# A vision tower on one core: tokens and projections as one pipeline over ten tiles, keys and queries turned by VectorE

## The chip, the cores and the metric

The kernel runs on one core of one Trainium2 chip. The metric is the device time of one execution in microseconds (us). The five engines named below are TensorE (PE in the profile, PEld for its weight loads), VectorE (DVE), ScalarE (ACT), GpSimd (POOL) and SyncE (SP), which here only issues DMAs; the row name SPq is its queue. All data is float32 unless it is called bfloat16.

## The reference

32 images of 96x96x3 become 36 patch tokens each, with two class tokens ahead: T = 38 tokens of width E = 256 per image, 1216 in all. The part that the change touches:

```python
h = layernorm(concat(cls, patches @ W + b) + pos) * gamma + beta
h = concat(cls_tok, h)                             # (32, 38, 256)
xp = silu(layernorm(h) @ W_in.T)
k, v, q = xp @ W_k.T, xp @ W_v.T, xp @ W_q.T       # as 8 heads of 32
beta = sigmoid(xp @ W_beta.T + b_beta)
S = 0                                              # 32x32 per image and head
for t in range(38):
    kn = k / (norm(k) + 1e-6)
    delta = v - S @ kn
    S = tanh(beta * S + outer(delta, kn))
    out = (S @ q) * silu(S @ q)
h = h + out @ W_out.T
h = h + layernorm(h)-fed block: attention, then a router and 8 experts
```

The recurrence over the 38 tokens is called the scan. What follows it (cell output, rotary products, attention, router, experts, combination) keeps its arithmetic.

## The kernel before, in words

A tile holds 128 rows of tokens. Tile i has 4 tokens of each of the 32 images (`STEPS` = 4); 1216 rows make nine full tiles and a tenth of 64 rows, `NT` = 10. Every stage is a block with its own program per engine, written out by hand; the order on an engine is the order of the code, and semaphores join the engines. Each stage begins when every engine has ended the one before.

**tokens_stage** (0 to 89 us). SyncE loads the patch weights, four tiles of patches, the positions of all tiles, three small tables, `ident` and then all weights. TensorE multiplies a tile by six chunks of weights (`project`, L169), turns the normalised tile (`turn`, L178) and multiplies by `W_in` in chunks of four tiles (`input_product`, L187). VectorE walks three groups of 2, 4 and 4 tiles: all sums of the group, all statistics, the inverse deviation (ScalarE takes the square root), and so on. Its first wait is for `tab_in`, which the load of `ident` completes. GpSimd adds bias and positions (L157) and then clears `kbd` and `qbd` (L159), the arrays of keys and queries by group that the scan reads: they hold every key in the 32 rows of its own group of images and zeros elsewhere. SiLU is done as a tanh on ScalarE and a product on VectorE.

**projections_stage** (89 to 192 us). A list PLAN sets one order for all engines. Keys and queries come out transposed, by groups n of 8 images (304 columns: L395 in pieces of 288 and 16), values and decays (`beta`) by tiles (L404). Squares of keys are summed by a product with a block matrix (L424), rooted by ScalarE, then `normalised` (L508 is its reciprocal over 608 columns) and the product on VectorE. `turn` on SyncE moves each group of keys and each of queries into `kbd` and `qbd` by four DMAs (L358), 32 in all. A value is split into three bfloat16 parts. Each tile's values go to `v_rows` in one DMA and its decays to `beta_rows` in four, through rings of three buffers; `biased` (L489) waits for the stores of the tile three before.

**scan_stage** (192 to 397 us). 38 steps t, each in two halves a of four images per group. In a half, TensorE subtracts what the state retrieves from the value (`values` L675, then `retrieved` L681), VectorE masks it (L660), TensorE forms the outer product (`update` L699), VectorE subtracts it from the decayed state that GpSimd made (L620, L665), and ScalarE takes the tanh (L627). `outs` (L689) are the outputs of the step before, `turn_keys` (L708) transposes the keys of the next step. ScalarE copies outputs to `o_buf` (L640), SyncE stores them (`store`, L580), waits, and loads the diagonal of them back as tokens (`load`, L585). Two halves alternate on the engines.

## Time and profile before

| | us |
|---|---|
| median of 3 runs | 924.72 (923.55 to 929.36) |
| the profiled execution | 924.69 |
| its span in the trace | 922.9 |
| around the span | 1.8 |
| tokens_stage, by the trace | 0 to 89 |
| projections_stage | 89 to 192.3 |
| scan_stage | 192.3 to 397 |
| cell output and rotary | 402 to 470 |
| attention | 480 to 594 |
| router, experts, combination | 595 to 923 |

Over the span PE is busy 73%, DVE 41%, ACT 32%, POOL 35%; the mean granted clock of TensorE is 0.861. These shares are averages over stages that have different limits. A row is read from the left: where, which engine, what operation, by which tile (out<-in), how often, and then its times. In views of windows each engine's figure is busy time within the stretch.

### The profile page before, as it was taken

The numbers are of one execution on the slowest core, as the hardware profiler recorded it, in microseconds if no ns is written. First come the engines' busy times: TensorE is split into PE (matmuls) and PEld (weight loads), VectorE is DVE, ScalarE is ACT, GpSimd is POOL, SyncE is SP. The second block draws the span as 40 slices with busy tenths as digits, with TensorE's granted clock in tenths as the row PEclk, the third lists the DMA queues.
The fourth block names the chain that finished last, engine by engine and source line by source line (L and its number), as shares of the span: only waits on it lengthen the run. The fifth ranks groups of instructions, "written<-read, shape, count | busy, mean of one in ns | idle before, by whom it ended". The sixth has DMA issues, their size and how long they took to land. (4 is left out here: it accounts for less than half of the span.)

```text
span 922.9 us, 15030 instructions
## 1 busy us (share of the span) xinstructions
PE 673.7 (73%) x5388; PEld 444.6 (48%) x5389; DVE 375.9 (41%) x743; ACT 291.1 (32%) x601; POOL 325.7 (35%) x259
## 2 busy tenths in 40 slices
PE   5374866168888888855959888550399999999940
PEld 4353542124444444443737777450267667666730
DVE  3645331526666565544455666352011111111113
ACT  0002532225555555564014544220122222222200
POOL 4500000149999898800365662005200000000026
PEclk9587967559999999977988999755599999999985
DMA  8000111389898988550000000198110011011014
GB/s 330 18 17 0 56 46 53 113 273 284 264 282 268 282 265 258 167 176 0 1 13 2 1 0 0 57 419 372 51 29 28 28 35 33 24 34 34 17 50 129
DMA packets 58337, 104.07 MB, mean 113 GB/s; under 512 B 16880, under 2 KB 46704, under 8 KB 53168
## 3 DMA queue, kind: packets, MB, share of 16 engines
q1 hardware_dynamic: 56432, 98.42, 32.5%
q0 software_dynamic: 1856, 4.98, 1.7%
q8 instruction: 32, 0.52, 0.2%
q14 instruction: 17, 0.14, 0.0%
HBM read 77.27 MB, written 23.63 MB: 109 GB/s over the span
## 5 line engine op out<-in xcount | busy, mean ns | idle before, releaser
L620 POOL TENSOR_TENSOR new_state<-beta,state 128x1024 f32<-128x1024 f32 x76 | 180.4, 2375 | 43.0 <-POOLq L56 21.7
L665 DVE TENSOR_TENSOR new_state<-new_state,ps 128x1024 f32<-128x1024 f32 x76 | 92.8, 1221 | 74.5 <-PE ps L699 73.5
L627 ACT ACTIVATE state<-new_state 128x1024 f32<-128x1024 f32 x76 | 80.3, 1056 | 80.8 <-DVE new_state L665 80.8
L1538 DVE TENSOR_TENSOR hidden<-ps,gate 128x352 f32<-128x352 f32 x52 | 27.3, 525 | 166.4 <-ACT gate L1522 166.4
L1583 POOL DMA_INDIRECT y_rows<-y_slots,slot_hi x10 | 10.0, 999 | 241.0 <-PEq L56 238.2
L1482 PE MATMUL ps<-expert_wd,hiddenT 128*128 (+1 forms) x312 | 76.8, 388 | 1.0 <-ACT hiddenT L1515 1.0
L1469 PE MATMUL ps<-expert_wg,xT_tile 128*128 x208 | 72.2, 471 | 0.6 <-ACT xT_tile L1506 0.6
L1469 PE MATMUL ps<-expert_wu,xT_tile 128*128 x208 | 71.2, 466 | 0.0
L699 PE MATMUL ps<-delta,keys_turned 32*128 32x256 f32 x608 | 56.1, 437 | 16.9 <-DVE delta L660 16.0
L1482 PEld LDWEIGHTS ps<-expert_wd,hiddenT 128*128 128x128 f32 (+1 forms) x312 | 55.2, 190 | 15.4 <-issue 9.9
L689 PE MATMUL ps<-state,queries_by_group 128*32 128x256 f32 x608 | 49.3, 397 | 11.3 <-ACT o_buf L640 10.0
L1522 ACT ACTIVATE gate<-ps 128x352 f32<-128x352 f32 x52 | 24.1, 463 | 91.2 <-PE ps L1469 91.2
L1469 PEld LDWEIGHTS ps<-expert_wu,xT_tile 128*128 128x128 f32 x208 | 40.2, 193 | 22.5 <-issue 1.0
L681 PE MATMUL ps<-state,keys_by_group 128*32 128x256 f32 x608 | 50.9, 408 | 0.0
L699 PEld LDWEIGHTS ps<-delta,keys_turned 32*128 32x128 f32 x608 | 26.2, 188 | 50.4 <-issue 47.6
L1040 POOL TENSOR_TENSOR k_masked<-k_rot,head_mask_t 128x304 f32<-128x304 f32 x64 | 50.2, 814 | 0.0
L1469 PEld LDWEIGHTS ps<-expert_wg,xT_tile 128*128 128x128 f32 x208 | 38.6, 196 | 18.5 <-issue 2.7
L1513 ACT ACTIVATE hiddenT<-ps 128x640 f32<-128x640 f32 x26 | 18.3, 703 | 79.0 <-PE ps L1460 79.0
L708 PE MATMUL ps<-ident,keys_by_group 128*32 128x128 f32 x608 | 27.1, 300 | 19.4 <-PEq L56 19.4
L660 DVE TENSOR_TENSOR delta<-ps,same_head 128x256 f32<-128x256 f32 x76 | 32.0, 421 | 19.7 <-PE ps L681 18.5
L1447 PE MATMUL ps<-ident,x_tile 128*128 128x128 f32 x52 | 10.2, 279 | 38.2 <-DMA x_tile<-x_slots 38.2
L169 PE MATMUL ps<-tok_w,beta 128*128 128x256 f32 x120 | 31.0, 425 | 6.2 <-DMA beta<-in_xT 6.2
(212 smaller groups left out, 1106.8 us busy)
## 6 DMA issues: line engine op xcount, KB each, us to landing
beta<-beta_rows SPq DMA_DIRECT2D x38, 1024.0 KB, 8.6
o_full<-o_buf SPq DMA_DIRECT2D x38, 256.0 KB, 8.2
expert_wd<-in_wd SPq DMA_DIRECT2D x1, 6144.0 KB, 33.2
expert_wg<-in_wg SPq DMA_DIRECT2D x8, 704.0 KB
expert_wu<-in_wu SPq DMA_DIRECT2D x8, 704.0 KB
beta<-in_xT SPq DMA_DIRECT2D x10, 384.0 KB, 5.1
x_slots<-empty_slot SPq DMA_DIRECT2D x1, 3328.0 KB, 11.9
x_tile<-x_slots SPq DMA_DIRECT2D x26, 128.0 KB, 2.0
```

The lines of the kernel that those rows point to most:

```text
L169: mm = pe.matmul(ps[:, PROJ + i % 4, 0:E], xt[i % RING][:, c, :], w[:, c, :], start=(c == 0), stop=(c == DC - 1))
L620: pool.tensor_tensor(Tb[a][:], beta[t % AHEAD][:, HALF * W * a:HALF * W * (a + 1)], S[a][:], ALU.mult).then_inc(t_ready[a], 1)
L627: act.activation(S[a][:], Tb[a][:], ACT.Tanh).then_inc(s_ready[a], 1)
L660: dve.tensor_tensor(blocks(D[a][:]), blocks(ps[:, R + a, 0:W]), mask[:].rearrange("q (h i) -> q h i", i=1).broadcast_to([P, NH_CELL, NCELL ...
L665: dve.tensor_tensor(tb, tb, ps[:, U:U + HALF, W * a:W * a + W], ALU.subtract).then_inc(a_ready[a], 1)
L681: mm = pe.matmul(ps[32 * b:32 * b + 32, R + a, 0:W], columns(kbd, t, HALF * a + b), S[a][:, W * b:W * b + W], start=False, stop=True)
L689: mm = pe.matmul(ps[32 * b:32 * b + 32, O, W * a:W * a + W], columns(qbd, t, HALF * a + b), S[a][:, W * b:W * b + W], start=True, stop=True)
L699: mm = pe.matmul(ps[:, U + b, W * a:W * a + W], kts[rows, t % 2, a, :], D[a][rows, :], start=True, stop=True)
L1040: mul = pool.tensor_tensor(km[:, s, c, k], keys.broadcast_to([P, HG, T]), mask.broadcast_to([P, HG, T]), ALU.mult)
L1469: mm = pe.matmul(ps[:, bank + k, 0:HALF], xT[:, s, i * P:(i + 1) * P], w[:, ds(e, 1), i, k * HALF:(k + 1) * HALF].rearrange("q a n -> q (a ...
L1482: mm = pe.matmul(ps[:, Y, 0:E], hT[0:w, 1 - s, j, :], wd[0:w, ds(e, 1), j, :].rearrange("q a n -> q (a n)"), start=(j == 0), stop=(j == FULL))
L1538: dve.tensor_tensor(h[:, s, k * HALF:(k + 1) * HALF], ps[:, U + k, 0:HALF], g[:, s, k * HALF:(k + 1) * HALF], ALU.mult).then_inc(h_ready, 1)
```

## The change

Both front stages become one, **front_stage**, over ten tiles of 128 rows each. The tenth tile now has the same form: half of its rows are spare, and they are carried through the whole kernel.

- TensorE runs one round per tile: the patch product of tile i, the turn of i-1, keys and queries of i-2 (one product with both weights), the input product of i-1, values and decays of i-2. Keys and queries come out by tokens, not transposed.
- VectorE runs tile by tile with the statistics of one tile in a chain. It sums squares of keys per head by a reduction, divides the key by its norm, and turns keys and queries by 32x32 blocks (`transpose`, L294 and L305). ScalarE writes each turned tile into `kbd` or `qbd` by four copies (`blocks`), each scaled by a mask column `own` that is one in its own group's rows and zero elsewhere; so the arrays need no clearing, and the 32 DMAs are gone. `kbd` and `qbd` are now laid out so that the 32 columns of one matmul are contiguous.
- Inverse deviations and key norms are powers on GpSimd, which also takes the second half of the sigmoid and the third part of the value. SiLU is one function of ScalarE.
- Decays of a tile are stored in one DMA. SyncE first clears the spare rows of `o_full` in 1 MB from the zeroed states and waits for it. It loads the operands of steps 0 and 1 of the scan after tile 1 is stored. `ident` is now behind 2112 KB of loads (weights, one tile, small tables); before it was behind 4416 KB.
- In the scan `values` is one matmul of 96 rows, where it was four of 12; `turn_keys` is two transposes, where it was eight matmuls. An output step is stored in two DMAs; outputs are loaded back every fourth step by four DMAs, where each step had one, and SyncE waits for stores only then. Ring sizes and the dependencies of the state are kept.
- Small: ScalarE copies an attention tile in two pieces, where it took three; spare rows of tile ten get slots of their own in `x_slots` and `y_slots`, and 256 of the latter's rows are cleared; the last output store is two DMAs.

```diff
-def tokens_stage(nc, d, ps, h_all, xpT, ident, wi, wts_in, later, kbd, qbd, beta_ring, S, o_all, zeroed):
-def projections_stage(nc, ps, xpT, wt, wts_in, kbd, qbd, v_rows, beta_rows, vrow, beta, S, zeroed, row_in,
...
+def front_stage(nc, d, ps, h_all, ident, later, kbd, qbd, v_rows, beta_rows, o_full, vrow, beta, S, zeroed, row_in,
...
+                sp.dma_start(beta_rows[tokens].rearrange("t i e -> i t e"), vb[:, s]).then_inc(b_out[s], 16)
+                sp.wait_ge(p2_ready, i + 1)
+                sp.dma_start(v_rows[tokens].rearrange("t i a e -> i t (a e)"),
+                             parts[:, s].rearrange("p a e -> p (a e)")).then_inc(v_out[s], 16)
...
+            sp.wait_ge(zeroed, 2)
+            spare = o_full[NT - 1].rearrange("b s n e -> (b s n e)").rearrange("(k p f) -> k p f", k=2, p=P)
+            for k in range(2):
+                sp.dma_start(spare[k], S[k][:]).then_inc(spare_out, 16)
+            sp.wait_ge(spare_out, 32)
+            for i in range(NT):
+                if i + RING < NT:
+                    tile(i + RING)
+                store(i)
+                if i == 1:
...
+            for i in range(1, NT + 2):
+                if i < NT:
+                    tokens(i)
...
+                if i >= 2:
+                    keys_queries(i - 2)
+                if i - 1 < NT:
+                    cell_input(i - 1)
+                if i >= 2:
+                    values(i - 2)
...
+                dve.wait_ge(sq_ready, i + 1)
+                dve.tensor_reduce(ss[:, s], sq[:, s].rearrange("p (h j) -> p h j", h=NH_CELL), AX.X, ALU.add).then_inc(ss_ready, 1)
+                if i >= 2:
+                    dve.wait_ge(q_out, i - 1)
+                dve.transpose(qT[:, s], ps[:, KQ + s, E:]).then_inc(qt_ready, 1)
+                dve.wait_ge(nrm_ready, i + 1)
+                dve.reciprocal(kr[:, s, 1], kr[:, s, 0]).then_inc(rn_ready, 1)
+                dve.wait_ge(rn_ready, i + 1)
+                per_head = kr[:, s, 1].rearrange("p (h a) -> p h a", a=1).broadcast_to([P, NH_CELL, NCELL])
+                dve.tensor_tensor(kn[:, s].rearrange("p (h j) -> p h j", h=NH_CELL),
+                                  ps[:, KQ + s, 0:E].rearrange("p (h j) -> p h j", h=NH_CELL), per_head, ALU.mult
+                                  ).then_inc(kn_ready, 1)
+                dve.wait_ge(kn_ready, i + 1)
+                if i >= 2:
+                    dve.wait_ge(k_out, i - 1)
+                dve.transpose(kT[:, s], kn[:, s]).then_inc(kt_ready, 1)
...
+            def blocks(i, src, ready, dst, done):
+                act.wait_ge(ready, i + 1)
+                steps = steps_in(i)
+                tiles = src[:, i % 2].rearrange("q (h b s) -> q s b h", h=NH_CELL, b=B8)[:, 0:steps]
+                for n in range(B4):
+                    cp = act.activation(dst[:, STEPS * i:STEPS * i + steps, :, n], tiles, ACT.Copy, scale=own[:, n:n + 1])
+                cp.then_inc(done, 1)
...
+                pool.wait_ge(mv_ready, 2 * i + k + 1)
+                pool.tensor_scalar(ve[:, s, k:k + 1], mv[:, s, k, 1:2], EPS_LN, None, ALU.add).then_inc(ve_ready, 1)
+                pool.wait_ge(ve_ready, 2 * i + k + 1)
+                pool.tensor_tensor(rs[:, s, k:k + 1], ve[:, s, k:k + 1], power[:, 0, 0:1], ALU.pow).then_inc(rs_ready, 1)
+                pool.wait_ge(ss_ready, i + 1)
+                pool.tensor_tensor(root[:, s], ss[:, s], power[:, 1], ALU.pow).then_inc(root_ready, 1)
+                pool.wait_ge(root_ready, i + 1)
+                pool.tensor_scalar(kr[:, s, 0], root[:, s], 1e-6, None, ALU.add).then_inc(nrm_ready, 1)
...
+                pool.tensor_scalar(vb[:, i % V], vb[:, i % V], 0.5, 0.5, ALU.mult, ALU.add).then_inc(b_ready, 1)
...
+                pool.tensor_tensor(parts[:, s, 2], rest[:, s], parts[:, s, 1], ALU.subtract).then_inc(p2_ready, 1)
...
+            for t in S:
+                pool.memset(t[:], 0.0).then_inc(zeroed, 1)
...
             def store(t):
+                i, s = t // STEPS, t % STEPS
                 sp.wait_ge(o_out, t + 1)
-                sp.dma_start(o_full[t].rearrange("a p e -> p a e"), obuf[:, t % 2]).then_inc(stored[t % 2], 16)
-
-            def load(t):
-                sp.wait_ge(stored[t % 2], 16 * (t // 2 + 1))
-                i, s = t // STEPS, t % STEPS
-                sp.dma_start(o_all[s:rows_in(i):steps_in(i), i].rearrange("p (h e) -> p h e", h=NH_CELL),
-                             same_head(o_full, t)).then_inc(o_in[i], 16)
+                rows = o_full[i].rearrange("(a b) s n e -> a s b n e", a=2)
+                for a in range(2):
+                    sp.dma_start(rows[a, s], obuf[:, t % 2, a]).then_inc(stored[t % 2], 16)
+
+            def load(i):
+                for s in range(2):
+                    sp.wait_ge(stored[s], 32 * len(range(s, STEPS * i + steps_in(i), 2)))
+                for n in range(B4):
+                    sp.dma_start(o_all[NCELL * n:NCELL * n + NCELL, i].rearrange("p (h e) -> p h e", h=NH_CELL),
...
-                if t >= 3:
-                    load(t - 3)
+                if t >= 3 and (t - 3) % STEPS == STEPS - 1:
+                    load((t - 3) // STEPS)
             store(T - 2)
-            load(T - 3)
+            load(NT - 2)
             store(T - 1)
-            load(T - 2)
-            load(T - 1)
+            load(NT - 1)
...
                     pe.wait_ge(row_in[t % AHEAD], 16 * (t // AHEAD + 1))
-                for b in range(HALF):
-                    mm = pe.matmul(ps[32 * b:32 * b + 32, R + a, 0:W], sel[:], vrow[t % AHEAD][:, HALF * a + b, :],
-                                   start=True, stop=False)
+                mm = pe.matmul(ps[:, R + a, 0:W], sel[:, a], vrow[t % AHEAD][:], start=True, stop=False)
...
                 for a in range(2):
-                    for b in range(HALF):
-                        mm = pe.matmul(ps[32 * b:32 * b + 32, KT, P * a:P * a + P], columns(kbd, t, HALF * a + b), ident[:],
-                                       start=True, stop=True)
+                    mm = pe.transpose(ps[:, KT, P * a:P * a + P],
+                                      kbd[:, t, HALF * a:HALF * a + HALF].rearrange("q b n h -> q (b n h)"), ident[:])
...
-                         zero[:].rearrange("q (a e) -> q a e", a=1).broadcast_to([P, TILES, E])).then_inc(emptied, 16)
-            sp.wait_ge(emptied, 16)
+            for slots, n in ((x_slots[0:TILES * P], TILES), (y_slots[TILES * P:], SLOTS // P - TILES)):
+                sp.dma_start(slots.rearrange("(n q) e -> q n e", q=P),
+                             zero[:].rearrange("q (a e) -> q a e", a=1).broadcast_to([P, n, E])).then_inc(emptied, 16)
...
-                        full = atT[:, e, 0:FULL].rearrange("q (m x) -> q m x", x=P)
-                        act.activation(full[:, :, ds((c - 2) * 2 * STEPS, 2 * STEPS)].rearrange("q m (i s) -> q m i s", i=2),
-                                       turned[:, e, :, 0:FULL // IMAGES].rearrange("q i (m s) -> q m i s", s=STEPS), ACT.Copy)
-                    rest = T - FULL // IMAGES
-                    act.activation(atT[:, :, ds((c - 2) * 2 * rest + FULL, 2 * rest)].rearrange("q e (i s) -> q e i s", i=2),
-                                   turned[:, :, :, FULL // IMAGES:T], ACT.Copy).then_inc(at_out, 1)
+                        rows = atT[:, e].rearrange("q (m x) -> q m x", x=P)[:, :, ds((c - 2) * 2 * STEPS, 2 * STEPS)]
+                        cp = act.activation(rows.rearrange("q m (i s) -> q m i s", i=2),
+                                            turned[:, e, :, 0:STEPS * NT].rearrange("q i (m s) -> q m i s", s=STEPS), ACT.Copy)
+                    cp.then_inc(at_out, 1)
...
                 sp.wait_ge(added[1], t + 1)
-                sp.dma_start(images[:, STEPS * t * E:(STEPS * t + steps_in(t)) * E].rearrange("i (t e) -> i t e", e=E),
-                             r[0:rows_in(t), t]).then_inc(stored, 16)
-            sp.wait_ge(stored, 16 * NT)
+                if t < NT - 1:
+                    sp.dma_start(images[:, STEPS * t * E:STEPS * (t + 1) * E].rearrange("i (t e) -> i t e", e=E),
+                                 r[:, t]).then_inc(stored, 16)
+                else:
+                    for s, rows in enumerate(rows_of(t)):
+                        sp.dma_start(images[:, (STEPS * t + s) * E:(STEPS * t + s + 1) * E], r[rows, t]).then_inc(stored, 16)
+            sp.wait_ge(stored, 16 * (NT - 1 + LAST))
```

TensorE before, from the fifth to the eleventh group of tokens_stage: patch products (L169), turns (L178) and input products (L187, by chunks of four tiles); the turned rows lie in a tile named beta.

```order
L178 MATMUL ps<-ident,beta 128x128 x4
L187 MATMUL ps<-zT,W_in_t 128x512 x4
L169 MATMUL ps<-tok_w,beta 128x256 x12
L178 MATMUL ps<-ident,beta 128x128 x8
L187 MATMUL ps<-zT,W_in_t 128x512 x4
L178 MATMUL ps<-ident,beta 128x128 x4
L187 MATMUL ps<-zT,W_in_t 128x192 x4
```


TensorE after, one round of the ten in front_stage:

```order
L201 MATMUL ps<-tok_w,tok_x 128x256 x6
L210 MATMUL ps<-ident,tok_z 128x128 x2
L229 MATMUL ps<-W_kq_t,xpT 128x512 x2
L219 MATMUL ps<-zT,W_in_t 128x128 x4
L238 MATMUL ps<-W_vb_t,xpT 128x512 x2
```


The three kinds of work stood in blocks of two to four tiles, with keys and values in a later stage; now each round has one tile's share of all.

VectorE before, the group of four tiles in tokens_stage, from its sums (L235) to its last statistics (L255); the normalised rows lie in the tiles named state:

```order
L235 TENSOR_TENSOR h_all<-ps,tok_pos 128x256 x4
L242 BN_STATS tok_stats<-h_all 128x6 x4
L225 BN_AGGR tok_mv<-tok_stats 128x2 x4
L227 TENSOR_SCALAR tok_ve<-tok_mv 128x4
L229 RECIPROCAL tok_rs<-tok_sd 128x4
L245 TENSOR_SCALAR state<-h_all,tok_mv,tok_rs 128x256 x4
L249 TENSOR_TENSOR state<-state,tok_gamma 128x256 x4
L252 TENSOR_TENSOR h_all<-state,tok_beta 128x256 x4
L255 BN_STATS tok_stats<-h_all 128x6 x4
```


VectorE after, in one round: statistics of tile i, in their midst the rest of a value of tile i-3 (L319), and then squares, transposes and norms of tile i-2:

```order
L268 BN_STATS tok_stats<-h_all 128x6
L270 BN_AGGR tok_mv<-tok_stats 128x2
L272 SCALAR_TENSOR_TENSOR tok_scaled<-h_all,tok_mv,tok_gamma 128x256
L319 TENSOR_TENSOR v_rest<-ps,v_parts 128x256
L279 SCALAR_TENSOR_TENSOR h_all<-tok_scaled,tok_rs,tok_beta 128x256
L282 BN_STATS tok_stats<-h_all 128x6
L286 BN_AGGR tok_mv<-tok_stats 128x2
L291 TENSOR_REDUCE k_ss<-k_squares 128x8
L294 STREAM_TRANSPOSE q_turned<-ps 128x256
L296 RECIPROCAL k_norm<-k_norm 128x8
L299 TENSOR_TENSOR k_normed<-ps,k_norm 128x256
L305 STREAM_TRANSPOSE k_turned<-k_normed 128x256
```


Each operation stood four times in a row, on independent tiles; now every one waits for the one ahead of it or for GpSimd, and the two transposes are new.

TensorE before, half a = 0 of one scan step: `retrieved`, `outs`, `update`, `values` and `turn_keys`:

```order
L681 MATMUL ps<-state,keys_by_group 32x256 x4
L689 MATMUL ps<-state,queries_by_group 32x256 x4
L699 MATMUL ps<-delta,keys_turned 128x256 x4
L675 MATMUL ps<-v_row,minus_part_rows 32x256 x4
L708 MATMUL ps<-ident,keys_by_group 32x128 x8
```


TensorE after, the same half:

```order
L611 MATMUL ps<-state,keys_by_group 32x256 x4
L619 MATMUL ps<-state,queries_by_group 32x256 x4
L629 MATMUL ps<-delta,keys_turned 128x256 x4
L606 MATMUL ps<-v_row,minus_part_rows 128x256
L637 MATMUL ps<-ident,keys_by_group 128x128 x2
```


The order is the same; `values` and `turn_keys` have three instructions where they had twelve.

## Rows read from the trace of the kernel before

**Rows 1.** Windows: length, PE, PEld, DVE, ACT, POOL busy (instructions), clock, DMA share, GB/s

```profile
0.00:38.00 38.00, 13.44 (x49) 11.18 (x51) 22.89 (x23) 1.69 (x3) 24.16 (x17) 0.79 0.54 200
38.00:89.00 51.00, 34.36 (x116) 23.55 (x116) 25.32 (x87) 8.23 (x21) 0.00 (x0) 0.79 0.06 16
89.00:193.00 104.00, 56.60 (x200) 33.98 (x200) 30.73 (x42) 33.50 (x79) 9.71 (x13) 0.74 0.25 76
193.00:212.00 19.00, 16.97 (x207) 7.63 (x199) 8.56 (x11) 7.58 (x10) 12.87 (x6) 0.65 0.98 322
212.00:262.00 50.00, 44.13 (x724) 22.64 (x728) 32.02 (x40) 28.86 (x41) 47.69 (x21) 1.00 0.89 271
```

**Rows 2.** Timeline from 14 to 37 us: start, length, engine, what

```profile
14.37 0.76 DVE L235 TENSOR_TENSOR h_all<-ps,tok_pos 128x256 f32<-128x256 f32 x2 [14.37 <-DMA ident<-in_ident]
...
21.88 14.96 DVE L227 TENSOR_SCALAR tok_ve<-tok_mv 128x2 f32<-128x2 f32 x1
28.37 8.19 POOL L159 MEMSET queries_by_group<- 128x9728 f32 x1
```

**Rows 3.** Waits of the first 193 us: total, times, longest

```profile
DVE beta L489 <- DMA beta_rows<-beta: 47.5, 7, 7.4
```

**Rows 4.** Timeline where the front hands over to the scan

```profile
181.79 6.06 SPq L358 DMA_DIRECT2D keys_by_group<-kT  x8
...
192.29 2.36 POOL L620 TENSOR_TENSOR new_state<-beta,state 128x1024 f32<-128x1024 f32 x1 [21.68 <-POOLq L56]
```

**Rows 5.** Timeline: four uncrowded stretches of TensorE between 60 and 102 us

```profile
63.61 5.34 PE L169 MATMUL ps<-tok_w,beta 128*128 128x256 f32 x24
...
68.79 0.60 PE L178 MATMUL ps<-ident,beta 128*128 128x128 f32 x4
...
86.43 1.57 PE L187 MATMUL ps<-zT,W_in_t 128*128 128x192 f32 x8 [0.42 <-ACT zT L279]
...
96.26 5.31 PE L404 MATMUL ps<-W_vb_t,xp2T 128*128 128x512 f32 x12
```

**Rows 6.** Groups by line and shape, whole span: busy us, mean ns, idle us before

```profile
L660 DVE TENSOR_TENSOR delta<-ps,same_head 128x256 f32<-128x256 f32 x76 | 32.0, 421 | 19.7 <-PE ps L681 18.5
...
L508 DVE RECIPROCAL k_norm<-k_norm 128x608 f32<-128x608 f32 x4 | 15.8, 3953 | 0.1
...
L531 POOL TENSOR_TENSOR v_parts<-beta,v_parts 128x256 bf16<-128x256 f32 x9 | 6.5, 731 | 72.3 <-ACT v_parts L455 72.3
...
L798 ACT ACTIVATE xnT<-ps,g_t 128x128 f32<-128x128 f32 x18 | 5.2, 370 | 3.0 <-PE ps L866 2.9
...
L225 DVE BATCH_NORM_AGGREGATE tok_mv<-tok_stats 128x2 f32<-128x6 f32 x20 | 2.0, 159 | 0.2
```

**Rows 7.** Timeline of one scan step in its steady part, 338 to 344 us

```profile
338.91 0.42 DVE L660 TENSOR_TENSOR delta<-ps,same_head 128x256 f32<-128x256 f32 x1
...
339.97 0.60 SPq L585 DMA_DIRECT2D xh_all<-o_full  x1
...
341.86 0.71 PE L699 MATMUL ps<-delta,keys_turned 32*128 32x256 f32 x8 [0.43 <-DVE delta L660]
...
342.63 1.22 DVE L665 TENSOR_TENSOR new_state<-new_state,ps 128x1024 f32<-128x1024 f32 x1 [0.87 <-PE ps L699]
...
343.90 0.42 DVE L660 TENSOR_TENSOR delta<-ps,same_head 128x256 f32<-128x256 f32 x1
```

**Rows 8.** From the page's costliest groups: busy us, mean ns, idle before, releaser

```profile
L620 POOL TENSOR_TENSOR new_state<-beta,state 128x1024 f32<-128x1024 f32 x76 | 180.4, 2375 | 43.0 <-POOLq L56 21.7
...
L708 PE MATMUL ps<-ident,keys_by_group 128*32 128x128 f32 x608 | 27.1, 300 | 19.4 <-PEq L56 19.4
...
L169 PE MATMUL ps<-tok_w,beta 128*128 128x256 f32 x120 | 31.0, 425 | 6.2 <-DMA beta<-in_xT 6.2
```

**Rows 9.** Waits from 250 to 470 us: ScalarE for the output store

```profile
ACT o_buf L640 <- DMA o_full<-o_buf: 11.1, 15, 1.5
```

**Rows 10.** Waits of the DMA-issuing queue, 0 to 400 us

```profile
SPq L585 <- DMA o_full<-o_buf: 79.0, 33, 4.0
```

More of the change, by code:

```diff
@@ L170, in project @@
                                    start=(c == 0), stop=(c == DC - 1))
[L171 removed]
+                mm.then_inc(xw_done, 1)
             def turn(i):
                 pe.wait_ge(z_ready, i + 1)
[L175 to L179 removed]
@@ new lines, in part1 @@
+                act.activation(parts[:, i % V, 1], rest[:, i % V], ACT.Copy).then_inc(p1_ready, 1)
+            for i in range(NT + 3):
+                if 1 <= i < NT + 1:
+                    copy_out(i - 1)
+                if i >= 3:
+                    part0(i - 3)
+                    decays(i - 3)
+                    blocks(i - 3, kT, kt_ready, kbd, k_out)
+                if 2 <= i < NT + 2:
+                    squares(i - 2)
+                if i >= 3:
+                    part1(i - 3)
+                if 1 <= i < NT + 1:
+                    silu(i - 1)
+                if i < NT:
+                    normalised(i)
+                if i == 2:
+                    act.wait_ge(wp_in, 64)
+                if 2 <= i < NT + 2:
+                    blocks(i - 2, qT, qt_ready, qbd, q_out)
@@ L526, in _ @@
             for t in S:
                 pool.memset(t[:], 0.0).then_inc(zeroed, 1)
[L528 to L539 removed]
+            pool.wait_ge(bias_in, 16)
@@ new lines, in _, with same_head @@
+            pool.wait_ge(power_ready, 2)
+            added(0)
+            for i in range(NT + 3):
+                if i + 1 < NT:
+                    added(i + 1)
+                if i < NT:
+                    deviation(i, 0)
+                    deviation(i, 1)
+                    offset(i)
+                if i >= 3:
+                    decays(i - 3)
+                    part2(i - 3)
+                if 2 <= i < NT + 2:
+                    norms(i - 2)
+def same_head(o_full, i, n):
+    block = NCELL
+    row = B4 * NH_CELL * NH_CELL * NCELL
+    return bass.AP(tensor=o_full.tensor, offset=(i * P + n) * NH_CELL * NH_CELL * NCELL,
+                   ap=[[row, STEPS * B8], [NH_CELL * block + block, NH_CELL], [1, block]])
@@ L1695, in per_token @@
     def per_token(rows):
-        return tiles(np.broadcast_to(rows, (IMAGES,) + rows.shape)).transpose(1, 0, 2)
+        return tiles(np.broadcast_to(rows, (IMAGES,) + rows.shape))
     z = np.zeros((T, E), np.float32)
```

689 lines of the change are left out of this document (265 added, 424 removed).

## The prediction

> **What bounds the kernel now.** I read the windows by stage first, because the shares over the whole span mix stages. In none of the three front windows is an engine full: TensorE is busy 13.4 of the first 38 us, 34.4 of the next 51 and 56.6 of the 104 of the projections, at a granted clock of 0.79, 0.79 and 0.74 [rows 1]. Sum: 104.4 us of TensorE work, some of it slowed by the clock, in 193 us. The timeline and the waits say what the rest is. VectorE starts at 14.37 us, after the load of `ident`; a tiny operation on two numbers then lasts 14.96 us while GpSimd clears `kbd` and `qbd` [rows 2]; in the projections VectorE waits 47.5 us in seven waits for the stores of decays [rows 3]; and from the issue of the last key DMAs at 187.85 us (181.79 + 6.06) to the scan's first operation at 192.29 us pass 4.4 us [rows 4]. These are waits of order, not work. The scan is different. In its steady part two masks of VectorE that lie one step apart begin at 338.91 and 343.90 us: 4.99 us a step, 2.495 a half [rows 7]. A half is a ring of VectorE 0.42, TensorE 0.71 (L699) and VectorE 1.22 us, 2.35 together, and handovers of 0.15 [rows 7]. GpSimd with 2.375 us a half is only just under it [rows 8].
>
> **The front.** It lasts 192.3 us now. I build the new one from rounds.
>
> TensorE per round, from stretches of it that ran with little idle time [rows 5]: the patch product is 24 records for two tiles in 5.34 us, so 2.67 a tile; the turn 4 records for two tiles in 0.60, so 0.30; the input product has 8 records of 128 columns, between 8 x 0.15 = 1.2 (the turn's records) and 1.57 (8 records of 192 columns), I take 1.4; keys with queries, and values with decays, are each what L404 is for one tile, 5.31 / 3 = 1.77. Sum 7.9 us, ten tiles 79.
>
> VectorE per round: eight operations on 128x256 at 0.42 (the row of L660 has that shape), two aggregations at 0.16 and a small reciprocal taken as 0.16 [rows 6] make 3.8 us that lie in a string with GpSimd's; the reduction and the query transpose run while GpSimd works. The reciprocal over 608 columns is 3.95 us, 6.5 ns each [rows 6]; over eight it is nothing. No transpose of VectorE is in the trace; bounds are the 0.42 of the same shape and the 1.22 of a four times larger operation [rows 6, 7], and I take 0.42.
>
> The Trainium skill ("VectorE: DVE Perf Modes", The three transpose paths) gives 311 ns for 128x128 in bfloat16, and says that it turns blocks of 32x32 alone. No run so far shows one. By it the 256 columns would be an estimated 0.6 us, or double that in float32.
>
> GpSimd per round: nine operations lie in the ring, since `norms` of tile i-2 stand behind `decays` and `part2` of tile i-3, and VectorE's reciprocal waits for `norms`. Two are on 256 columns; the trace has such a one at 0.73 (L531) [rows 6]. For the seven on one to eight columns, three of them powers, there is no row. A lower end is nothing; an upper end is 0.73 each for plain ones and twice that for powers. Near the row of VectorE's aggregation (0.16) I take 0.2: 1.5 + 1.4 = 2.9 us. With 3.8 of VectorE and some ten handovers of 0.05 (0.15 over three in the scan's ring) the VectorE–GpSimd ring is 7.2 us; with the upper end (4 x 0.73 + 3 x 1.46 + 1.46 = 8.8) it is 13, which I think out of proportion for eight columns; 10.6 is where I end the range.
>
> ScalarE has 16 operations a round of 0.37 (128x128) or some 0.45 for 256 columns [rows 6], 6 to 7.5 us. So three engines stand at 7.9, 7.2 and 7; TensorE is the bound, and because such neighbours pass delays to each other I add 0.3 a round, 3 us.
>
> Around the rounds: 6.2 us until the first patches are there, as before [rows 8]; the first two rounds wait for chains of VectorE, GpSimd and ScalarE on one tile, nearly empty on TensorE, 6 us; the clock, at 0.79 in the first 38 us and 1.00 only where TensorE is busy 44 of 50 us [rows 1], costs at the beginning 4; after the last product the last tile's chain and store need 4; the handover 4.4 as now and 0.6 for an issue [rows 4, 7] make 5. Sum 6.2 + 79.1 + 3 + 6 + 4 + 4 + 5 = 107.3 us, a gain of 85.0. What goes: the 14.4 us start (`ident` is behind 2112 KB rather than 4416, so about 7, and it is then late for nothing but tile 0), the clearing with its 15 us on VectorE, the 47.5 us of store waits (stores now come once per 8 us in one DMA; one of the present waits is at most 7.4 us for four DMAs [rows 3]), the 32 key DMAs, and the block product of the norms. What is late next is TensorE. The clearing of 1 MB of `o_full` is ahead of the load of tile 4 on SyncE; the tile is needed four rounds in, at about 40 us, so it is covered; uncovered it would cost its 3 us at the 322 GB/s of the scan's start [rows 1].
>
> **The scan.** TensorE loses three quarters of `turn_keys` (L708 is 27.1 us over 38 steps, so 0.5 a step [rows 8]) and as much again of `values`, 1 us of the 4.4 it is busy in a step (44.1 of 50 [rows 1]). It is not on the ring of 2.495 us, so this I cost at nothing. What can go is at the edges: in the first 19 us the clock is 0.65, and six halves (POOL x6) took 3.17 us each [rows 1]; if TensorE comes out of a busy front warm, 6 x 0.68 = 4 us. ScalarE's waits for the output store are 11.1 us [rows 9], and SyncE, which sits 79 us waiting to load outputs back [rows 10], will do that every fourth step alone. Against this a store is two DMAs and every fourth step issues four loads at 0.60 [rows 7], 2.4 us on a queue that has 5 us a step and 2.4 of other work: it fits, just. Bounds: 4 + 10 us gained, 10 lost (one us per burst). I take -4.
>
> **The rest.** After the last store four loads stand where two stood and the wait is for two stores, one issue more and a landing not overlapped: 2; the last output store 0.5. The attention copies (three to two per cycle) and the 256 cleared rows lie beside other work: nothing.
>
> Sum from the profiled execution, 924.69 us, which is the median (924.72): 924.7 - 85.0 - 4 + 2.5 = 838 us.
>
> **Rivals.** First, the VectorE–GpSimd ring bounds the round, by slow powers or small operations of GpSimd. For it: a tiny VectorE operation took 14.96 us beside a GpSimd memset [rows 2], so the two hinder each other, and the new round strings them together. Against: the ring has 0.7 us of room and the operations are small. At 9.3 us a round instead of 8.2: +11, 849 us; at 10.6, 862.
>
> The Trainium skill ("GPSIMD Engine Reference", 8. Key points) says that GpSimd shares its SBUF interfaces with VectorE and contends with instructions that have two SBUF inputs, and that VectorE is about twice as fast for elementwise work. It speaks against moving work to GpSimd; the 14.96 us agree with the first half.
>
> Second, the clock stays at the 0.79 of the old front: 7.9 / 0.79 = 10.0 a round and 100 in all in place of 86, +14 to +17, 854 us. For it: all three front windows [rows 1]. Against: there TensorE was busy under 70%, here it would be nearly full.
>
> Third, the output waits of the scan go as well: -10, 828 us.
>
> Fourth, the stores of values and decays still hold the rings of three buffers, 4 us in each round (half of today's 7 a wait): +40, 878 us.
>
> Fifth, the other side: TensorE, with 1 us less to do in a step, waits in short gaps and falls to its lower clock (0.5 of full, 1.2 GHz) in front and scan. A round is then 15.8 us and the front 183, -9. In the scan TensorE's 3.4 us a step become 6.8, a half at least 3.4, and with L699 on the ring (0.71 more) likely 3.6: 76 x 1.1 = +84. It is about 1000 us. It decides from a half of 2.495 + (85 + 1.5) / 76 = 3.63 us with the front as predicted. The half at 0.65 took 3.17 [rows 1], so that even a weak clock does not reach it; against it speaks also that the clock was 1.00 at 88% busy, and 70% remain.
>
> **Chances.** Forecast 0.52, GpSimd ring 0.20, clock 0.12, scan gains more 0.09, stores 0.03, lower clock all through 0.04. The range takes in the first four and their bounds: 816 (the third together with no coupling, no cold start and a shorter fill) to 864. About 1% is what a measurement of this kernel can tell from no change. Faster by over 1% 0.95, within it 0.02 (a mixture of stores and weak clock), slower 0.03.
>
> **What would show it.** Right: the scan's first GpSimd product at 105 to 110 us; patch products of neighbouring tiles 8.2 us apart with TensorE over 90% busy; halves of 2.5 us with granted clock 1.00 from the scan's first step; no wait for `beta_rows`. The ring rival shows as TensorE waiting for z or for the norms while GpSimd's powers take over 0.5 us each; the clock rival as rounds with no waits and a clock of 0.8; the stores as VectorE waiting for DMAs. I would be most wrong if the price of a small GpSimd power were that of a large operation, or if the fill of the first rounds were several tiles long.

## The result, and the profile after

The changed kernel takes 1205.17 us (1202.27 to 1207.31, 4 runs) against 926.74 (923.55 to 929.36) for the kernel before, a ratio of 1.300 with an interval of 1.295 to 1.306. I had said 838, between 816 and 864. It is 278 us slower, and not by a case that I had thought of.

The scan can be cut out of both traces by GpSimd's first and last product. Timeline of the kernel before, then of the changed one (start, length, engine, what):

```profile
389.16 4.85 POOL L620 TENSOR_TENSOR new_state<-beta,state 128x1024 f32<-128x1024 f32 x2 [0.48 <-ACT state L627]
```

```profile
155.22 4.65 POOL L552 TENSOR_TENSOR new_state<-beta,state 128x1024 f32<-128x1024 f32 x2 [2.70 <-POOLq L57]
...
670.11 2.37 POOL L552 TENSOR_TENSOR new_state<-beta,state 128x1024 f32<-128x1024 f32 x1 [0.43 <-ACT state L559]
```

With the start at 192.29 in [rows 4], the front went from 192.3 to 155.2 us (-37.1), the scan from 394.0 - 192.3 = 201.7 to 672.5 - 155.2 = 517.3 (+315.6), and all behind it from 528.9 to 530.7 (+1.8). The sum, 280.3, is the difference of the spans. A step of the scan takes 13.6 us instead of 5.3 on the mean.

Windows of the changed kernel, with the columns of [rows 1]; the first three are its front:

```profile
0.00:38.00 38.00, 27.86 (x101) 20.37 (x103) 13.43 (x37) 13.20 (x24) 15.74 (x34) 0.91 0.50 180
38.00:89.00 51.00, 18.75 (x67) 11.89 (x65) 9.79 (x28) 15.23 (x31) 11.79 (x24) 0.70 0.28 77
89.00:155.00 66.00, 38.41 (x136) 21.27 (x134) 26.66 (x75) 47.80 (x98) 31.20 (x53) 0.89 0.20 64
...
250.00:400.00 150.00, 64.98 (x536) 24.62 (x536) 32.02 (x40) 30.24 (x42) 47.94 (x21) 0.65 0.28 97
```

Its waits up to 660 us (total, times, longest):

```profile
DVE new_state L597 <- PE ps L629: 348.6, 70, 18.6
POOL new_state L552 <- ACT state L559: 306.3, 66, 13.2
ACT o_buf L572 <- DMA o_full<-o_buf: 281.4, 32, 17.7
...
POOL tok_pos L411 <- DMA tok_pos<-in_t_pos: 46.4, 7, 32.9
...
DVE k_norm L296 <- POOL k_norm L430: 32.4, 10, 3.6
PEld ps L201 <- DMA tok_x<-in_xT: 30.4, 2, 30.0
...
POOL new_state L552 <- DMA beta<-beta_rows: 23.7, 3, 12.6
```

The third row is the one to follow: ScalarE's wait for the output store went from 11.1 us [rows 9] to 281.4, and the two above it only pass it on around the ring. But the window says that this is no lack of DMA engines: in the scan they are busy 28% (16 x 0.28 = 4.5 engines) and move 97 GB/s, where they were busy 89% at 271 [rows 1]. Bytes per step are the same: 1024 + 256 + 48 + 32 KB. The single packets bear it out: from 250 to 400 us there are exactly four in flight for 79% of the time; in the kernel before, from 250 to 300 us, there are 14 or more for 80%. A few engines were full, and the rest idle.

The reason is in a helper whose change I had read past; it is part of the same change:

```diff
-    groups = beta_rows[t].rearrange("(a n) f -> a n f", a=1).broadcast_to([NCELL, B4, B8 * E])
+    groups = beta_rows[t].rearrange("(n b) (a e) -> n a (b e)", n=B4, a=1).broadcast_to([B4, NCELL, B8 * E])
```

The block transposes of VectorE leave the keys of group n in partitions 32n to 32n+31; before, group n had every fourth partition. So the 1 MB load of decays for a step now walks 4 groups outermost and 32 repeats within, where it walked 32 and 4. The output stores have 4 images outermost (4x32x256), where they had 128 rows. The rule of the Trainium skill for this ("DMA: Bandwidth & Descriptors", Why a DMA increments its semaphore by 16 and not by 1) is that a transfer uses the largest number of engines up to 16 that divides the slowest dimension of both sides. The trace agrees: 4.5 of 16, and four packets in flight.

The front shows the same fault. Timelines of TensorE and of SyncE's queue in the changed kernel:

```profile
53.01 1.88 PE L238 MATMUL ps<-W_vb_t,xpT 128*128 128x512 f32 x4
84.05 5.36 PE L201 MATMUL ps<-tok_w,tok_x 128*128 128x256 f32 x12 [29.16 <-DMA tok_x<-in_xT]
```

```profile
50.76 0.67 SPq L95 DMA_DIRECT2D beta<-beta_rows  x1
51.48 0.43 SPq L89 DMA_DIRECT2D v_row<-v_rows  x1
51.95 0.56 SPq L95 DMA_DIRECT2D beta<-beta_rows  x1
52.55 0.58 SPq L145 DMA_DIRECT2D tok_x<-in_xT  x1
```

Two early loads of decays stand ahead of the patches of tile 6, which are asked for at 52.6 us and whose product begins at 84.1.

### The profile page after: what moved, and what is told of

Same layout as the page of the kernel before. It is cut to its first block and busy times, and to the rows that moved or that the text cites. A ratio compares the mean times of both kernels' runs of the same rounds, so it can differ in the third digit from the quotient of the medians.

```text
span 1203.2 us, 13535 instructions
## 1 busy us (share of the span) xinstructions
PE 716.6 (60%) x4580; PEld 431.9 (36%) x4581; DVE 345.4 (29%) x733; ACT 320.7 (27%) x633; POOL 350.3 (29%) x338
## 5 line engine op out<-in xcount | busy, mean ns | idle before, releaser
L619 PE MATMUL ps<-state,queries_by_group 128*32 128x256 f32 x608 | 74.7, 581 | 261.7 <-ACT o_buf L572 260.5
L619 PEld LDWEIGHTS ps<-state,queries_by_group 128*32 128x32 f32 x608 | 22.1, 153 | 296.1 <-ACT o_buf L572 276.3
L572 ACT ACTIVATE o_buf<-ps 128x512 f32<-128x512 f32 x38 | 22.6, 596 | 289.4 <-DMA o_full<-o_buf 288.6
L629 PE MATMUL ps<-delta,keys_turned 32*128 32x256 f32 x608 | 80.4, 613 | 7.3 <-DVE delta L592 5.8
L611 PE MATMUL ps<-state,keys_by_group 128*32 128x256 f32 x608 | 65.6, 515 | 0.0
L629 PEld LDWEIGHTS ps<-delta,keys_turned 32*128 32x128 f32 x608 | 35.4, 272 | 63.7 <-issue 63.7
L201 PE MATMUL ps<-tok_w,tok_x 128*128 128x256 f32 x120 | 34.4, 447 | 35.8 <-DMA tok_x<-in_xT 29.4
L201 PEld LDWEIGHTS ps<-tok_w,tok_x 128*128 128x128 f32 x120 | 27.1, 230 | 43.9 <-DMA tok_x<-in_xT 30.4
```

Of the source, the lines that this page charges most:

```text
L201: mm = pe.matmul(ps[:, XW + i % 2, 0:E], x[:, i % RING, c, :], w[:, c, :], start=(c == 0), stop=(c == DC - 1))
L611: mm = pe.matmul(ps[32 * b:32 * b + 32, R + a, 0:W], columns(kbd, t, HALF * a + b), S[a][:, W * b:W * b + W], start=False, stop=True)
L619: mm = pe.matmul(ps[32 * b:32 * b + 32, O, W * a:W * a + W], columns(qbd, t, HALF * a + b), S[a][:, W * b:W * b + W], start=True, stop=True)
L629: mm = pe.matmul(ps[:, U + b, W * a:W * a + W], kts[rows, t % 2, a, :], D[a][rows, :], start=True, stop=True)
```

## The experiments

**Which transfers are at fault.** Four kernels: the load of decays spread, the store spread, both, and the fault put alone into the kernel before.

```diff
-    groups = beta_rows[t].rearrange("(n b) (a e) -> n a (b e)", n=B4, a=1).broadcast_to([B4, NCELL, B8 * E])
-    sp.dma_start(beta[s][:], groups).then_inc(beta_in[s], 16)
+    for n in range(B4):
+        group = beta_rows[t, B8 * n:B8 * n + B8].rearrange("b (a e) -> a (b e)", a=1).broadcast_to([NCELL, B8 * E])
+        sp.dma_start(beta[s][NCELL * n:NCELL * n + NCELL], group).then_inc(beta_in[s], 16)
...
```

> The changed kernel, with each load of decays (1 MB, one DMA whose outermost dimension is the 4 groups) issued as four DMAs of 32 partitions. Theory A (a DMA whose outermost dimension is 4 runs on 4 of the 16 DMA engines; the trace of the changed kernel shows a DMA share of 0.26, or 4.2 engines, at 105 GB/s in the scan): 1 MB takes 10 us so and 2.5 us over all, the step of the scan falls from 12.3 us to 5.5 to 6.5 (the stores stay on four engines), and the 32.9 us for which the front waits for a tile behind two such loads go: 1205 - 33 - 38 x 6.3 = 930 us, give or take 20. Theory B (SyncE's queue is the bound, since the loads of values wait 8 to 9 us in it for their issue): three issues more a step make it slower, 1205 to 1260. Theory C (TensorE's clock of 0.62 to 0.66 lengthens the scan by itself): no change in the step, 1170 to 1205.

Measured: 927.43 us (925.32 to 938.80), ratio 1.004 (1.000 to 1.008). One edit takes back 278 us: the front is 134.5 us in the trace and the scan 267.0, 7.0 a step. Theories B and C are out. That the total met theory A's 930 is partly luck: the front gave 20.7 us where 33 were expected, and the scan gave 250.3 where 38 x 6.3 = 239 were expected, since its step had been 13.6 us and not 12.3.

```diff
-                rows = o_full[i].rearrange("(a b) s n e -> a s b n e", a=2)
+                rows = o_full[i].rearrange("b s n (h e) -> (b s n h) e", h=NH_CELL)
                 for a in range(2):
-                    sp.dma_start(rows[a, s], obuf[:, t % 2, a]).then_inc(stored[t % 2], 16)
+                    at = (2 * s + a) * P
+                    sp.dma_start(rows[at:at + P], obuf[:, t % 2, a]).then_inc(stored[t % 2], 16)
```

> The changed kernel, with each half step's outputs stored to one contiguous 128 KB (the loads back keep their old addresses, so they fetch other outputs and the result is not the reference's; bytes and counts are the same). Theory A with the decays alone at fault: the store leaves the four engines, 256 KB less of 1280 on them, step 12.3 to 10.3 us, 1205 - 76 = 1130. If the store alone were at fault (ScalarE waits 281 us for it by the trace): about 930. Theories B and C: 1205.

Measured: 1110.47 us (one run). The store has its share, 95 us. But with the stores spread ScalarE still waits 202.7 us for them, and with the decays spread instead 68.8: most of the wait that named the store (281 us) was for decays queued on the same engines.

> Both edits of the two runs before (the result is not the reference's, as there). Theory A: all traffic on all engines, the step is the ring of 2.5 us a half again, 5.0 to 5.1 us; 1205 - 33 - 38 x 7.25 = 897 us, give or take 10, and what is left over 838 is the front's rounds of 10.1 us rather than 8.2 and a drain of 14 us. Theory B: over 1200.

Measured: 883.13 us (877.79 to 888.47), ratio 0.958 (0.954 to 0.962). With both spread, the change is a gain of 4%. It is 4 us below the range of theory A, though the step is longer than it said: the scan takes 221.7 us in the trace, 5.8 a step on the mean, where 5.0 to 5.1 were expected.

```diff
-    groups = beta_rows[t].rearrange("(a n) f -> a n f", a=1).broadcast_to([NCELL, B4, B8 * E])
+    groups = beta_rows[t].rearrange("n (a f) -> n a f", a=1).broadcast_to([B4, NCELL, B8 * E])
```

> The kernel before, with one line changed: the load of decays walks 4 groups outermost and 32 repeats within (the groups' decays then reach other partitions, so the result is not the reference's; bytes are the same). Theory A: the load runs on 4 engines, 10 us for each MB, the step from 4.99 to 10.5 to 12, 925 + 38 x 6.3 = 1165 us, 1130 to 1190. Theories B and C: 925.

Measured: 1178.56 us (one run). One line in the old kernel, same bytes, costs 255 us against the 923.67 us of the kernel before beside it. Its window, then those of the run with both transfers spread (which answers the 2.495 us a half that I had forecast):

```profile
300.00:400.00 100.00, 58.55 (x620) 25.21 (x624) 26.83 (x33) 25.12 (x35) 40.05 (x17) 0.69 0.35 126
```

```profile
130.00:150.00 20.00, 12.88 (x108) 5.24 (x108) 6.79 (x9) 5.75 (x11) 10.03 (x5) 0.63 0.76 195
...
200.00:250.00 50.00, 39.29 (x476) 16.47 (x464) 28.05 (x37) 25.60 (x35) 41.32 (x19) 0.97 1.01 242
```

The last has 19 halves in 50 us, 2.63 each, with the DMA engines full at 242 GB/s. The kernel before had 21 at 0.89 and 271 [rows 1]. The window above it, at the start of the scan, has a granted clock of 0.63.

**What bounds a round of the front.** With the decays spread, a round took 10.0 us where I had 8.2. GpSimd's groups in the changed kernel, and VectorE's transpose of the keys:

```profile
L428 POOL TENSOR_TENSOR k_root<-k_ss,exponents 128x8 f32<-128x8 f32 x10 | 16.6, 1659 | 0.0
L418 POOL TENSOR_TENSOR tok_rs<-tok_ve,exponents 128x1 f32<-128x1 f32 x20 | 11.3, 567 | 1.7
...
L439 POOL TENSOR_TENSOR v_parts<-v_rest,v_parts 128x256 bf16<-128x256 f32 x10 | 6.7, 672 | 6.9 <-ACT v_parts L384 6.9
...
L416 POOL TENSOR_SCALAR tok_ve<-tok_mv 128x1 f32<-128x1 f32 x20 | 5.5, 275 | 23.1 <-DVE tok_mv L286 13.6 <-DVE tok_mv L270 8.9
...
L305 DVE STREAM_TRANSPOSE k_turned<-k_normed 128x256 f32<-128x256 f32 x10 | 4.5, 445 | 0.3
...
L434 POOL TENSOR_SCALAR betas<-betas 128x256 f32<-128x256 f32 x10 | 4.0, 404 | 6.9 <-ACT betas L380 6.9
L423 POOL TENSOR_SCALAR tok_nb<-tok_mv,tok_rs 128x1 f32<-128x1 f32 x10 | 2.9, 288 | 1.0
L430 POOL TENSOR_SCALAR k_norm<-k_root 128x8 f32<-128x8 f32 x10 | 2.6, 256 | 0.9
```

The first edit moves the norms ahead in GpSimd's order; the second is on SyncE:

```diff
+                if 2 <= i < NT + 2:
+                    norms(i - 2)
                 if i >= 3:
                     decays(i - 3)
                     part2(i - 3)
-                if 2 <= i < NT + 2:
-                    norms(i - 2)
```

```diff
+            tile(RING)
+            tile(RING + 1)
             for i in range(NT):
-                if i + RING < NT:
-                    tile(i + RING)
+                if i + RING + 2 < NT:
+                    tile(i + RING + 2)
                 store(i)
-                if i == 1:
+                if i == 6:
...
```

> The run with four loads of decays (927 us), in which GpSimd does the norms of tile i-2 ahead of the decays and third part of tile i-3. Its front rounds take 10.0 us; VectorE waits 3.65 us of each for the norms, GpSimd 2.6 us for the positions of the next tile. Theory R (the round is the ring of VectorE and GpSimd through the norms): the norms come 1.07 us sooner (0.40 + 0.67), the round 9.0, with the three last rounds -11, 916 us. Theory L (the round is a ring through SyncE: the load of tile i+4 stands behind the store of tile i-1, which waits for the third part, and GpSimd adds bias to that tile ahead of everything in the next round): the third part comes 1.9 us later, seven rounds are 1.9 longer and the last three 1.1 shorter, 937 us.

Measured: 939.93 us (937.15 to 945.89); the front grew from 134.5 to 141.2. Theory L has the direction: the norms done sooner made it slower, since the store behind the third part is what the next tile's load waits for. Of its 10 us the front shows 6.7.

> The run with four loads of decays, in which SyncE loads the patches and positions of each tile two stores sooner, and the operands of steps 0 and 1 of the scan after all tiles (before, the second of them held tile 6 for 12.8 us). Both theories see those 12.8 go. Theory R: nothing else, 914 us. Theory L: the addition moves into the time in which GpSimd waits, the round is 9.0 rather than 10.0, 907 us or less.

Measured: 919.12 us (913.52 to 926.46), ratio 0.994 (0.990 to 0.997); front 120.3. Patch products of neighbouring tiles start 9.3 us apart, where R has 10.0 and L 9.0. The total met neither (914 and 907): of the front's 14.2 us, 12.8 are what both expected, so L stands on the round more than on the time. Timeline of TensorE there:

```profile
53.81 2.75 PE L204 MATMUL ps<-tok_w,tok_x 128*128 128x256 f32 x12
...
63.09 2.75 PE L204 MATMUL ps<-tok_w,tok_x 128*128 128x256 f32 x12
```

> Both edits of the two runs before. Theory L with the ring of norms behind it at 9.0 us: the round is 8.0, or the 7.9 of TensorE; -13 - 7 x 2.0 - 3 x 1.07, 897 us. Theory R: 903. A rival for both, that ScalarE with its 16 operations of the round, eight of them 0.66 us, is next at 8.5 to 9: 903 to 907.

Measured: 912.29 us (906.30 to 922.97), ratio 0.982 (0.975 to 0.990); front 112.9, round 8.28. The round is near the 8.0 that was expected, the whole 15 us more: the scans of these runs vary by some us (263 to 270 in their traces), so fronts are read from the traces.

> As the run with both edits, and the power of one half of the keys' norms is left out on GpSimd (1.66 us each; the keys are divided by the square of their norm, so the result is not the reference's). If the ring of norms is the bound at 8.0, the round falls to TensorE's 7.4 to 7.9 and the last three by 1.66: -5 to -12 on the run before, 887 us. If TensorE or ScalarE bound, only the last rounds: -3 to -5.

Measured: 900.86 us (897.34 to 901.95); front 103.1, round 7.28, and no wait of VectorE for the norms among the large ones. So GpSimd's ring was the bound down to 7.3. What bounds there is either of two engines: over one such round TensorE and ScalarE both have no idle time.

```profile
57.98:65.29 7.31, 7.31 (x32) 4.79 (x31) 5.14 (x14) 7.31 (x16) 4.12 (x10) 1.00 0.13 47
```

**A version that spreads the stores and is complete.** On the run with both edits:

```diff
-    o_full = nc.dram_tensor("o_full", (NT, B8, STEPS, B4, NH_CELL * E), F32).ap()
+    o_full = nc.dram_tensor("o_full", (NT, STEPS, B8, B4, NH_CELL * E), F32).ap()
...
+                sp.dma_start(o_full[i, s].rearrange("(a b) n (h e) -> (b n h) a e", a=2, h=NH_CELL), obuf[:, t % 2]
+                             ).then_inc(stored[t % 2], 16)
...
+                for n in range(B4):
+                    sp.dma_start(o_all[NCELL * n + s:NCELL * n + NCELL:STEPS, i].rearrange("p (h e) -> p h e", h=NH_CELL),
+                                 same_head(o_full, i, s, n)).then_inc(o_in[i], 16)
```

> The front of the run with both edits (four loads of decays, early tiles, norms first: 912 us), and outputs stored so that all DMA engines take part: o_full has the steps of a tile outside the images, a step is one store of 128 rows of partitions, and four small loads fetch a step back, where the changed kernel had four per four steps. Theory A: the scan is no longer held by stores on four engines; its step goes from 6.9 us to the 5.35 of the run with both edits of the first round, -38 x 1.5 = -57, 855 us, 848 to 862. Rival Q: SyncE now has ten issues a step, 0.44 to 0.5 us each, 4.4 to 5 us, plus waits for stores between them: step 6.0, 880 us.

Measured: 882.87 us (882.13 to 885.87), ratio 0.955 (0.951 to 0.959): better than both kernels, and rival Q's time. One step's issues on SyncE in its trace:

```profile
230.81 0.38 SPq L89 DMA_DIRECT2D v_row<-v_rows  x1
231.29 1.77 SPq L96 DMA_DIRECT2D beta<-beta_rows  x4
233.10 0.42 SPq L512 DMA_DIRECT2D o_full<-o_buf  x1
233.57 2.78 SPq L519 DMA_DIRECT2D xh_all<-o_full  x4
```

They add up to 5.35 us of a step of 6.2, and SyncE hardly waits between them: its waits from 150 to 330 us are 3.0 us in all, where the run with both transfers spread has 58.7 in the same window. Its longest there, this version's ahead of that run's:

```profile
SPq L512 <- ACT o_buf L579: 2.5, 7, 0.6
```

```profile
SPq L530 <- POOL new_state L554: 24.7, 12, 3.7
SPq L518 <- DMA o_full<-o_buf: 22.1, 7, 3.9
```

That speaks for rival Q's mechanism, the issues of SyncE, as the bound. The DMA engines are at 0.99 at the same time, and no run takes issues away without changing anything else, so their share isn't shown to be nothing. Theory A also started from a step of 5.35 us that the run with both spread has in its middle alone; its mean is 5.8.

**Why full engines move less.** The load of decays in the kernel before was cut in four, with one row repeated or with different rows, to 32 neighbouring partitions; and, last, to every fourth.

```diff
+    for n in range(B4):
+        group = beta_rows[t, n].rearrange("(a f) -> a f", a=1).broadcast_to([NCELL, B8 * E])
+        sp.dma_start(beta[s][NCELL * n:NCELL * n + NCELL], group).then_inc(beta_in[s], 16)
...
```

> The kernel before, with the load of decays cut into four DMAs of 32 partitions, each reading one row of 8 KB 32 times (the groups' decays reach other partitions, so the result is not the reference's). It asks why the scan of the changed kernel has a step of 5.35 us with the DMA engines full, where it was 4.99. Theory N (three more DMAs a step, with their own small packets): 5.3, 925 + 12 = 937 us. Theory S (all engines read the same 8 KB at once): the same here, and less in the next run. Otherwise: 925.

Measured: 955.59 us (953.60 to 961.98), ratio 1.035 (1.028 to 1.041). The one-line fault in the kernel before wrote the same rows to the same partitions in one DMA and took 1178.56: 223 of its 255 us go when the transfer reaches all engines, and some 30 stay.

> As the run before, but each DMA reads 32 different rows of 8 KB (other decays than the step's, so the result is not the reference's). Theory N: 937 us again. Theory S: 925.

Measured: 959.75 us (955.56 to 967.36), ratio 1.038 (1.031 to 1.045). Theory S is out, and N seemed to hold at two to three times its price. The next run rested on N.

```diff
+        group = beta_rows[2 * p:2 * p + 2, B8 * n:B8 * n + B8].rearrange("t b (a e) -> a t (b e)", a=1)
+        sp.dma_start(beta[s][NCELL * n:NCELL * n + NCELL], group.broadcast_to([NCELL, 2, B8 * E])).then_inc(beta_in[s], 16)
...
+    sp.dma_start(vrow[s][:], v_rows[2 * t:2 * t + 2].rearrange("t i a e -> (i a) t e")).then_inc(row_in[s], 16)
```

> The run with spread stores (883 us), in which decays and values are loaded for two steps at a time: four DMAs of 512 KB and one of 96 KB for two steps, so 7.5 DMAs a step where it had ten; bytes are the same. Three more DMAs a step cost the kernel before 30 us, 0.27 us for each DMA and step. Theory N (the DMA engines, full at a share of 0.99 to 1.04, pay for every DMA beside its bytes): -2.5 x 0.27 x 38 = -26, 857 us, 850 to 865. Rival (what fills the engines is the bytes, or their order): no change, 883. Rival (a pair of steps can be asked for later than a single step, since its buffer is free only after two steps): waits of GpSimd for decays, 890 to 900.

Measured: 951.89 us (951.57 to 957.75). The last rival came true and cost more than I had priced. Its waits from 115 to 420 us:

```profile
POOL new_state L557 <- DMA beta<-beta_rows: 83.3, 17, 8.6
```

For N it says nothing clean, but the slices in which its engines are 90% busy still move only some 200 to 226 GB/s with fewer, larger transfers (which still go to 32 neighbouring partitions each).

```diff
-        sp.dma_start(beta[s][NCELL * n:NCELL * n + NCELL], group).then_inc(beta_in[s], 16)
+        sp.dma_start(beta[s][n::B4], group).then_inc(beta_in[s], 16)
```

> The kernel before with the load of decays cut into four DMAs, one for each group, as in the run with one repeated row, but each writes to every fourth partition rather than to 32 neighbours (that is where the group's decays belong, so nothing is left out). The 32 neighbours took 956 us, against 925 of the kernel before. Theory N (the number of DMAs): 956 again. Theory P (a DMA that writes to 32 neighbouring partitions is slower on the same engines, whatever the number): 925 to 932. In between, both have a share.

Measured: 917.82 us (916.14 to 922.23), ratio 0.995 (0.992 to 0.998). Four DMAs cost nothing; 32 neighbouring partitions do. Windows of the run with neighbours (one repeated row), and of this one:

```profile
230.00:330.00 100.00, 82.41 (x1264) 40.58 (x1252) 55.29 (x71) 50.72 (x70) 81.05 (x36) 0.96 1.04 239
```

```profile
230.00:330.00 100.00, 88.34 (x1448) 44.93 (x1440) 64.05 (x81) 57.62 (x81) 95.29 (x41) 1.00 0.91 277
```

By share and rate, full engines would move 239 / 1.04 = 230 GB/s to neighbours and 277 / 0.91 = 304 to every fourth partition. The pages of both runs show it without that division. The columns are packets, MB, and the time of the packets as a share of 16 engines over the span; the spans are 954.1 and 920.4 us:

```profile
q1 hardware_dynamic: 58256, 98.43, 37.7%
```

```profile
q1 hardware_dynamic: 58256, 98.43, 32.5%
```

The same packets took 20% more time (37.7% of 954.1 against 32.5% of 920.4). Between 230 and 330 us the mean packet of 8 KB took 0.58 us to neighbours and 0.42 to every fourth partition.

## Why the prediction was wrong, point by point

**What bounded the kernel before** stands: its waits of order in the front went. VectorE starts at 11.4 us after the first patch product instead of at 14.4 after `ident`, the clearing and the waits for `beta_rows` stores are gone. With nothing left out of the arithmetic, the front comes down to 112.9 us.

**The front, -85.0 predicted, -37.1 measured.** The terms for TensorE held: a round in which it has no idle time is 7.28 us, and I had 7.9. The transpose took 0.445 us where I had taken 0.42. Three terms failed. (1) The first loads of decays were costed at nothing: on four engines they hold tile 6; spreading them gave 155.2 - 134.5 = 20.7 us, and moving them behind the tiles is in the next. (2) SyncE's order, load of tile i+4 behind the store of tile i-1, I had not seen as a ring; with the rest of (1) it cost 134.5 - 120.3 = 14.2. (3) The small operations of GpSimd were taken at 0.2; plain ones took 0.26 to 0.29, one-column powers 0.57, the eight-column power 1.66. With the measured sizes the seven small operations are 3.9 us instead of 1.4 and the two large ones 1.1 instead of 1.5, so my ring of 7.2 becomes 9.3. The first rival had this mechanism, and 9.3 was measured once SyncE was out of the way; that it named the very number is luck, since it was worked out from no size. The order of norms was worth 120.3 - 112.9 = 7.4 and that power 112.9 - 103.1 = 9.8.

**The scan, -4 predicted, +315.6 measured.** This is the step that failed. I counted the new DMAs of a step and their issue time on SyncE's queue, and wrote that they fit. The load of decays, whose pattern the change also alters, was no term of the sum: it was put at nothing without a reason, and it costs 278 of the 322 us that the two transfers are worth. I did not ask over how many engines each transfer spreads, though the windows stood in front of me with the DMA engines at 0.89 to 0.98 in the scan [rows 1]: where they are that full, any change in the shape of a 1 MB transfer is the first suspect. The ring of 2.495 us a half is right only while the data arrive; my bounds of 14 gained and 10 lost held no case in which they don't. Even with both transfers spread the scan is 221.7 us, 20 more than before, where I had 4 less. Four loads to 32 neighbouring partitions each, which alone cost the kernel before 30 us, are enough to explain it. Nor did the 4 us for a clock that is up from the first step come: it was 0.63 from 130 to 150 us in that run, at the scan's start. The granted clock did fall in the scan, to 0.65, as in the fifth rival, but in consequence of the waits: with both transfers spread it is 0.97 again between 200 and 250 us.

**That TensorE's saving in the scan is worth nothing** fits the traces: the fastest ten halves in a row took 2.51 us each with both transfers spread, and 2.49 in the kernel before. It wasn't tried by itself.

**The rest, +2.5 predicted, +1.8 measured.** The sum agrees; its parts were not measured one by one.

**The chances.** 0.03 for slower was far too little. The rival that I lacked is a general one: the new layout of an array changes the shape of each transfer that touches it.

The cause is shown in both directions, by undoing it (-278 and, with the store, -322 us) and by making it alone in the old kernel (+255 us). What stays open is how much of the complete version's step of 6.2 us the full DMA engines hold, beside SyncE's issues, and whether fewer issues would shorten it.

## What to carry to other kernels

Where a change alters a layout, write down for each transfer its outermost dimension on both sides and the partitions that it writes, before and after; in a stage whose DMA engines are near full, this comes ahead of counting instructions. The front shows that a stage with engines far from full isn't safe either: two such loads held the next tile for 20.7 us. When an engine waits for a DMA while the DMA share is low, compare share times 16 with the outermost dimensions of what is in flight; the transfer named in the wait need not be the one at fault. And when an order on one engine is changed, ask which queue's next load stands behind the step that was put off.

## What the runs showed of the hardware

- Same bytes, other outermost dimension: with 4 outermost in the 1 MB load and in the stores, the scan's transfers ran at 97 GB/s with 4.5 engines busy, against 271 GB/s at 0.89 of 16. The load alone, in the kernel before, made it 126 GB/s at 0.35.
- Four loads of 256 KB to 32 neighbouring partitions each cost the kernel before 30 us (one repeated row) and 35 us (different rows) over 38 steps, to every fourth partition nothing. The Trainium skill ("SBUF — State Buffer", Door 1: The DMA port swizzle) says that partitions 0 to 31 reach 8 of the 16 ports. The direction agrees; here, with other transfers in the mix, the full engines lose a quarter (230 against 304 GB/s), and the same packets take 20% more time over the whole kernel.
- A power on GpSimd took 0.57 us for one column and 1.66 for eight, an addition on eight columns 0.26.
- VectorE's transposes of 128x256 float32 took 0.44 us, from PSUM as from SBUF, much the same as the 0.42 us of the mask product of that shape [rows 6].
